# A fused attention and expert kernel on one core: the first tile's last products in other banks, and a new order of work

**Profile.** How to read it: one execution, slowest core, us unless ns; L and a number is a source line. 1 busy time by engine, 2 the same in 40 slices (tenths; PEclk the granted TensorE clock), 3 DMA queues, 4 the chain that set the end, 5 groups by cost and what they waited for, 6 DMA issues and landing times.

```text
span 78.0 us, 1538 instructions
## 1 busy us (share of the span) xinstructions
PE 70.9 (91%) x452; PEld 44.7 (57%) x452; DVE 58.7 (75%) x221; ACT 58.1 (75%) x101; POOL 58.6 (75%) x83
## 2 busy tenths in 40 slices
PE   3999986999989999999999999999999999998800
PEld 1333532454525699877944455576586897894600
DVE  4488799889859949999999699989893995435330
ACT  4993999999379994899999979894954179434320
POOL 6972768583989799899898899688997606993900
PEclk9999999999999999999999999999999999999999
DMA  0699999999999999997616094798797689866265
GB/s 1 197 344 407 418 422 416 412 405 412 412 411 416 399 409 412 414 403 290 140 30 269 0 193 76 72 169 171 139 134 134 134 193 399 338 277 269 102 250 196
DMA packets 17096, 20.85 MB, mean 267 GB/s; under 512 B 12352, under 2 KB 12352, under 8 KB 17088
## 3 DMA queue, kind: packets, MB, share of 16 engines
q1 hardware_dynamic: 16944, 20.75, 79.5%
q10 hardware_dynamic: 144, 0.00, 0.1%
HBM read 13.67 MB, written 4.19 MB: 229 GB/s over the span
## 4 chain that ended last, share of the span: by engine, by line
PE 46%; DMA 21%; SPq 14%; DVE 11%; issue 2%; ACT 1%; ACTq 0%
DMA x_all<-in_x_dram 21%; PE bank L923 18%; SPq L201 9%; PE bank L1017 5%; PE bank L1005 5%; PE bank L1045 5%; PE bank L1047 4%; PE bank L1046 4%; SPq L198 3%; DVE x_all L694 3%; PE bank L1024 2%; DVE stats L649 2%; PE bank L1030 1%; PE bank L984 1%; DVE bank L749 1%
## 5 line engine op out<-in xcount | busy, mean ns | idle before, releaser
L923 PE MATMUL bank<-q,a1T 128*128 128x512 f16 x128 | 31.5, 379 | 0.6 <-issue 0.4
L308 POOL TENSOR_SCALAR q<-ctx_f,fixed,given 128x1024 uint8<-128x1024 f32 x16 | 19.1, 1198 | 5.0 <-DMA ctx_f<-in_ctx_dram 4.8
L923 PEld LDWEIGHTS bank<-q,a1T 128*128 128x128 f16 x128 | 11.6, 98 | 13.0 <-issue 2.1
L694 DVE SCALAR_TENSOR_TENSOR x_all<-bank,fixed,x_all 128x512 f32<-128x512 f32 x16 | 11.7, 743 | 1.6 <-PE bank L923 1.6
L649 DVE BATCH_NORM_STATS2 stats<-x_all 128x6 f32<-128x512 f32 x16 | 10.6, 685 | 2.5 <-DMA x_all<-in_x_dram 2.5
L348 POOL TENSOR_TENSOR x_all<-ctx_f,x_all 128x512 f32<-128x512 f32 x6 | 7.6, 1276 | 4.9 <-ACT ctx_f L522 4.7
L1068 PE MATMUL bank<-warm 128*128 128x512 f16 x29 | 9.7, 500 | 1.2 <-DVE warm L777 1.2
L483 ACT ACTIVATE unread<-x_all,ln 128x1024 bf16<-128x1024 f32 x8 | 9.1, 1142 | 1.4 <-DVE ln L703 1.4
L344 POOL TENSOR_TENSOR ctx_f<-bT,ctx_f 128x1024 f16<-128x1024 f32 x4 | 8.6, 2140 | 0.8 <-ACT ctx_f L514 0.7
L443 ACT ACTIVATE q<-x_all,shift,scale 128x512 uint8<-128x512 f32 x10 | 7.7, 809 | 1.9 <-DVE shift L673 1.1
L1005 PE MATMUL bank<-wT,x2T 128*128 128x136 f32 x64 | 8.7, 280 | 0.0
(11 more groups left out here) (124 smaller groups left out, 131.2 us busy)
## 6 DMA issues: line engine op xcount, KB each, us to landing
ctx_f<-in_ctx_dram SPq DMA_DIRECT2D x16, 512.0 KB, 14.5
x_all<-in_x_dram SPq DMA_DIRECT2D x7, 512.0 KB, 11.7
out_dram<-x_all SPq DMA_DIRECT2D x6, 512.0 KB, 4.4
out_dram<-x_all SPq DMA_DIRECT2D x4, 256.0 KB, 2.2
wT<-in_down_dram SPq DMA_DIRECT2D x1, 544.0 KB, 15.4
x_all<-in_x_dram SPq DMA_DIRECT2D x2, 256.0 KB, 3.7
bT<-in_up_dram SPq DMA_DIRECT2D x1, 512.0 KB, 16.2
ctx_f<-ctx_f SPq DMA_TRANSPOSE x8, 3.2
```

The costliest lines, as they stand in the source:

```text
L308: ts(low_bytes(q2[:, k, :]), ctx_f[:, n, :], r_s2, g_z2, ALU.mult, ALU.add).then_inc(q2_ready, 1)
L694: stt(out=x_half(t, h), in0=banks[MAIN[t][h]][:, :], scalar=s12, in1=x_half(t, h), op0=ALU.mult, op1=ALU.add, accum_out=col(SUM0 + h, t)). ...
L923: return nc.tensor.matmul(banks[MAIN[t][h]][:, :], a1T[:, t, k, :], q2[:, k, H * h:H * h + H], start=(k == 0), stop=(k == K - 1))
```

**Starting point.**

| | before |
|---|---|
| time, median of 3 runs | 79.88 us (79.83 to 79.93) |
| profiled execution, its own time | 79.82 us |
| span of the profile | 78.0 us |
| busy: PE | 70.9 us, 91% |
| busy: DVE, ACT, POOL | 58.7, 58.1, 58.6 us, 75% each |
| TensorE clock granted over the span | 1.00 |
| DMA moved | 20.85 MB |
| chain that ended last | PE 46%, DMA 21%, SP queue 14%, DVE 11% |

**Computes.**

```python
def fake_quant(x, scale, zp):                 # to whole numbers 0..255 and back
    q = jnp.clip(jnp.round(x / scale + zp), 0, 255)
    return (q - zp) * scale

def reference(x, ctx, s1, z1, s2, z2, route_w, A, Bw):
    # x: 2 x 512 x 1024, ctx: 2 x 1024 x 1024, 8 experts of rank 16
    x = x + jnp.matmul(fake_quant(layernorm(x), s1, z1), fake_quant(ctx, s2, z2))
    n = layernorm(x)
    logits = jnp.einsum('bsd,ed->bse', n, route_w)
    v, i = jax.lax.top_k(logits, 1)           # one expert for each row
    h = jnp.einsum('bsd,erd->bser', n, A)
    wh = (one_hot(i[..., 0], 8) * v)[..., None] * h
    return x + jnp.einsum('bser,eor->bso', wh, Bw)
```

**Patch.** The first tile's last products move from banks 0 and 1 to banks 2 and 3, like those of tiles 1 to 6, and the waits that guarded the old banks change with them. Three of the 24 filling products at TensorE's start go. On the load queue w is now ahead of the sixth tile of x, b goes from behind w to behind the third block of the second context matrix, and a few other loads change places. GpSimd makes the low part of b after the second matrix's blocks instead of before them, and the small offsets later. The lists of GpSimd, ScalarE, VectorE and TensorE get a new order. The split parts of the tiles' rows lie in other buffers, with a wait to match. The diff is cut to these parts; of the long lists it shows TensorE's middle in full.

```diff
-    WARM = 24
+    WARM = 21
...
+        SPLIT_AT = (0, 1, 2, 3, K)
+        SPLIT_T_AT = (4, 5, 6, 7, K + 1)
...
-        LORA = [(0, 1)] + [(2, 3)] * 6 + [(4, 5)]
+        LORA = [(2, 3)] * 7 + [(4, 5)]
...
# loads
             load_ctx(0, 0)
+            load_x(2)
             load_ctx(0, 1)
-            load_x(2)
...
+            load_x(4)
             load_ctx(0, 5)
-            load_x(4)
             load_ctx(0, 6)
             load_ctx(0, 7)
+            load_w()
             load_x(5)
-            load_w()
+            load_ctx(1, 0)
+            load_ctx(1, 1)
+            load_x(6)
+            load_ctx(1, 2)
             load_b()
-            load_ctx(1, 0)
-            load_x(6)
             load_x(7)
-            load_ctx(1, 1)
-            load_ctx(1, 2)
             load_ctx(1, 3)
...
             transpose_a1(5)
-            store(0)
             transpose_a1(6)
             transpose_high(3)
+            transpose_a1(7)
+            store(0)
             transpose_low(3)
-            transpose_a1(7)
# GpSimd (the offsets left out)
             newton(4)
             fold_w()
-            low_part_of_b()
             quantise_ctx(1, 0)
+            quantise_ctx(1, 1)
+            quantise_ctx(1, 2)
             newton(5)
-            quantise_ctx(1, 1)
-            quantise_ctx(1, 2)
+            newton(6)
             quantise_ctx(1, 3)
             quantise_ctx(1, 4)
-            newton(6)
             quantise_ctx(1, 5)
             quantise_ctx(1, 6)
             quantise_ctx(1, 7)
+            low_part_of_b()
             newton(7)
             scale_x2(3)
...
# ScalarE, high_part_of_x2
-                if t == SPLIT[0]:
-                    act.wait_ge(q2_ready, K)
+                act.wait_ge(q2_ready, max(K, SPLIT_T_AT[SPLIT.index(t)] + 1))
# ScalarE, from the fifth tile's quantisation on
             quantise_half(4, 0)
-            square_w()
+            quantise_half(4, 1)
             copy_x2T(0, 0)
+            row_sum(4)
+            copy_x2T(0, 1)
+            square(0)
+            copy_x2T(1, 0)
+            root(5)
+            copy_x2T(1, 1)
+            sums_of_w()
             high_part_of_b()
-            copy_x2T(0, 1)
-            root(5)
-            square(0)
-            sums_of_w()
-            quantise_half(4, 1)
-            copy_x2T(1, 0)
+            copy_x2T(2, 0)
             root(6)
+            copy_x2T(2, 1)
             square(1)
-            copy_x2T(1, 1)
+            evict_a1T(4)
             quantise(5)
-            copy_x2T(2, 0)
-            copy_whT(0)
-            copy_x2T(2, 1)
             centre(5)
             square(2)
...
# TensorE, own_banks (tiles 4 and on)
-                    pe.wait_ge(res_ready[0], h + 1)
+                    pe.wait_ge(x2T_ready, 2 * WHOLE.index(1) + h + 1)
# TensorE, lora
                 if t == 0:
                     pe.wait_ge(b_lo_ready, 1)
-                    pe.wait_ge(x2T_ready, 2 + h + 1)
+                    pe.wait_ge(lo_ready, h + 1)
...
# TensorE's list before, from block_product(3, 5)
-            block_product(3, 5); logits(0, 1); transpose_x2(1, 1); block_product(3, 6)
-            logits(1, 0); transpose_x2(2, 0); block_product(3, 7); transpose_wh(0)
-            transpose_x2(2, 1); logits(1, 1); transpose_a1(4, 0); lora(0, 0)
-            logits(2, 0); transpose_a1(4, 1); logits(2, 1); lora(0, 1)
-            block_product(4, 0); transpose_wh(1); block_product(4, 1); block_product(4, 2)
-            block_product(5, 0) ... block_product(5, 4); lora(1, 0)
# and after
+            logits(0, 1); block_product(3, 5); transpose_x2(2, 1); block_product(3, 6)
+            transpose_a1(4, 0); logits(1, 0); transpose_a1(4, 1); logits(1, 1)
+            block_product(4, 0); block_product(3, 7); block_product(4, 1); block_product(4, 2)
+            transpose_wh(0); block_product(4, 3); logits(2, 0); block_product(4, 4)
+            logits(2, 1); block_product(4, 5); transpose_wh(1); block_product(4, 6)
+            block_product(5, 0); block_product(5, 1); block_product(4, 7); block_product(5, 2)
+            block_product(5, 3); block_product(5, 4); lora(0, 0); block_product(5, 5)
+            transpose_wh(2); block_product(5, 6); lora(0, 1); block_product(5, 7); lora(1, 0)
...
```

More of the change, by code:

```diff
@@ L41, in build @@
     WHOLE = tuple(t for t in range(T) if t not in SPLIT)
-    LOW_ON_POOL = (3, 4, 5, 6)
+    LOW_ON_POOL = SPLIT
     ADD_ON_POOL = (4, 5, 6)
@@ L404, in _ @@
             quantise_ctx(1, 7)
+            take_offset(1)
+            low_part_of_b()
+            take_offset(2)
             newton(7)
             scale_x2(3)
+            take_offset(3)
             take_offset(4)
+            take_offset(5)
             low_part_of_x2(3)
-            take_offset(5)
+            take_offset(6)
+            take_offset(7)
             scale_x2(4)
-            take_offset(6)
             low_part_of_x2(4)
@@ L414, in _ @@
             low_part_of_x2(5)
-            take_offset(7)
             scale_x2(6)
@@ L608, in _ @@
             square(6)
+            root2(6)
+            high_part_of_x2(6)
             copy_whT(3)
-            root2(6)
+            copy_whT(4)
             copy_x2T(7, 0)
-            high_part_of_x2(6)
-            copy_whT(4)
             square(7)
@@ L617, in _ @@
             take(4, 1)
+            take(5, 0)
             copy_x2T(7, 1)
-            take(5, 0)
+            copy_whT(6)
             take(5, 1)
-            copy_whT(6)
             take(6, 0)
+            take(6, 1)
             copy_whT(7)
-            take(6, 1)
             take_last_quarter()
@@ L807, in _ @@
             newton(3)
-            split_rest()
             half_stats(4, 0)
@@ L811, in _ @@
             var_of(4)
+            split_rest()
             evict_a1T(3)
-            half_stats(5, 0)
             join(0, 0)
             join(0, 1)
+            half_stats(5, 0)
+            join(1, 0)
             half_stats(5, 1)
-            join(1, 0)
+            mean2(0)
             var_of(5)
             join(1, 1)
-            mean2(0)
+            join(2, 0)
             half_stats(6, 0)
@@ L823, in _ @@
             half_stats(6, 1)
-            join(2, 0)
+            join(2, 1)
+            var_of(6)
             variance2(0)
-            var_of(6)
-            join(2, 1)
+            scales_of_w()
+            half_stats(7, 0)
+            evict_a1T(4)
+            mean2(2)
             pick(0)
-            half_stats(7, 0)
+            half_stats(7, 1)
+            join(3, 0)
             variance2(1)
-            mean2(2)
-            join(3, 0)
-            split_whT(0)
+            pick(1)
             join(3, 1)
-            evict_a1T(4)
             mean2(3)
[L837 to L842, removed]
             variance2(2)
             var_of(7)
+            pick(2)
+            split_variance2(3)
+            split_whT(0)
+            join(4, 0)
             scale2(3)
+            join(4, 1)
             split_whT(1)
+            finish(0, 0)
+            mean2(4)
             low_part_of_w()
[L848 to L852, removed]
             split_variance2(4)
             join(5, 0)
+            scale2(4)
             join(5, 1)
-            scale2(4)
-            finish(1, 0)
+            finish(0, 1)
             mean2(5)
             split_whT(2)
+            finish(1, 0)
             join(6, 0)
+            split_variance2(5)
             finish(1, 1)
+            scale2(5)
             join(6, 1)
-            split_variance2(5)
+            gain2(3)
+            mean2(6)
+            pick(3)
+            split_variance2(6)
             gain2(4)
-            mean2(6)
-            scale2(5)
-            pick(3)
+            gain2(5)
+            scale2(6)
+            join(7, 0)
             finish(2, 0)
-            join(7, 0)
-            split_variance2(6)
+            join(7, 1)
+            mean2(7)
             split_whT(3)
-            scale2(6)
-            gain2(5)
             finish(2, 1)
             pick(4)
-            join(7, 1)
+            gain2(6)
             finish(3, 0)
             split_whT(4)
-            mean2(7)
             finish(3, 1)
             pick(5)
+            variance2(7)
             split_whT(5)
-            variance2(7)
-            gain2(6)
             pick(6)
@@ L897, in own_banks @@
                     pe.wait_ge(joined, 2 * 2 + h + 1)
-                    pe.wait_ge(x2T_ready, 2 * len([u for u in WHOLE if u < 2]) + h + 1)
+                    if 2 in WHOLE:
+                        pe.wait_ge(x2T_ready, 2 * WHOLE.index(2) + h + 1)
                 else:
-                    pe.wait_ge(res_ready[0], h + 1)
+                    pe.wait_ge(x2T_ready, 2 * WHOLE.index(1) + h + 1)
             def transpose_a1(t, h):
@@ L1077, in _ @@
             fill(2)
+            block_product(0, 0)
             transpose_a1(0, 1)
             fill(3)
-            block_product(0, 0)
             transpose_a1(1, 0)
@@ L1084, in _ @@
             transpose_a1(1, 1)
```

(88 more changed lines are left out.)

27 lines of the change are left out of this document (12 added, 15 removed).

**Outcome.** The kernel now needs 1.2% more time.

| | before | after |
|---|---|---|
| time, median of 4 runs each | 79.91 us (79.83 to 80.29) | 81.01 us (80.66 to 81.12) |
| ratio after / before | | 1.0119 [1.0093, 1.0144] |
| profiled execution, its own time, and span | 79.82 and 78.0 us | 80.98 and 79.2 us |
| busy: PE | 70.9 us, 91% | 69.8 us, 88% |

The kernel became slower by 1.2%. The ratios leave out executions in a slower state of the chip (further down one of 83.46 us and one of 81.29). TensorE has 1.1 us less busy time, three fills among it, in a span that is 1.2 us longer: it stands still somewhere. In the listing after, the lines stand three or four numbers higher than in the listing before (L927 is the old L923, L1028 the old L1024). The first view is the page of after: head, TensorE's busy time, and the shares of the chain that ended last.

The account below looks back on a forecast made before the run. The prediction took loads to bound the start and TensorE everything from about 22.5 us. Closing gaps gains at most some 0.9 us, new waits leave 0.4 net: 79.88 - 0.4 = 79.5 us, range 78.7 to 80.4.

Parts of the forecast that it names:

- TensorE sets the end from 22.5 us on: From about 22.5 us TensorE's instructions follow almost without a gap until the last pick's chain; loads set what comes before.
- the three fills less bring nothing: TensorE's start, before 10 us: no gain, since products with the eighth context block wait for its load and GpSimd's quantising.
- up to 0.9 us of gaps would close: TensorE after 22.55 us: same work, so the gain is at most its gaps, some 0.9 us; net 0.4 after new waits.
- the gaps between 33 and 36 us: TensorE around the first tile's early pick and last products: about 0.3 us lost at two products, 0.1 or more after transposes.
- the wait for a tile of x on VectorE: VectorE waited 1.08 us for a tile of x, with the first tile's pick and last products standing early behind it.
- few smaller ones: Further small TensorE gaps, not listed singly, counted with the named gaps into the gain of at most some 0.9 us.
- the fifth tile's transposes would wait for a copy behind the rounding of b: New TensorE wait taking back part of the gain: the copy stands behind b's rounding, which lands later; no size given.
- the strongest way to the other side: Sixth tile's centred operand arrives late by transposing transfer; its earlier products stall 0.5 us beyond the gain: 80.4 us; slower overall 0.27.
- new waits take part of it back: TensorE in the new order: new waits, the fifth tile's transposes named, reduce the gain of some 0.9 us to 0.4 net.

**Why the prediction was wrong.**

The kernel took 81.01 us where 79.5 was forecast, slower by a ratio of 1.0119 [1.0093, 1.0144] against the kernel before.

**The main cause.** TensorE stands still for 1.61 us, from 54.34 to 55.95 us, at the fourth tile's logits (their low part), because the transposing transfer that brings this low part is late: it lands at 55.90 where it landed at 52.57 before. It was issued 1.85 us later, and it flew 5.18 us instead of 3.70. In its flight lay a transfer of 16 KB of instructions, which came at 51.35 and took 1.47 us, and a store of 512 KB was issued just ahead of it. Runs that only split some filling products at the start into smaller ones, with the same work, moved the instruction transfer to 47.3 us. With eight split, the low part flew 3.84 us, the store still ahead of it, and stopped TensorE no more, the kernel took 80.49 us (ratio 1.0057 [1.0028, 1.0086]), and the transfer that now had the instructions in its flight, the fourth tile's high part, took 4.59 us instead of 3.04 and stopped TensorE for 0.92 us. With six split and the store moved to the end as well, the high part was hit in the same way (4.55 us, a stop of 0.89) and the low part, free of both, flew 3.26 us. In all nine runs of the new order the high part was issued from the same place: it flew 3.03 to 3.04 us in the five where no instruction transfer came into its flight and 4.55 to 4.60 in the four where one did.

How the 1.61 us divide is worked out, not run. TensorE reached these products at about 54.2. The later issue with a flight of 3.26 us gives 50.72 + 3.26 = 54.0, no stop; with the 3.84 us behind the store it gives 54.6, a stop of some 0.4. So about 1.2 us need the instruction transfer. The store may have its part in them: by the packets of the trace, the store's 4 KB packets were served one after another until 54.45, and twenty packets of 256 bytes, the size that the transposing transfers move, had begun between 53.22 and 53.61 and all ended at 54.78 to 54.81.

**What it was not.** With the store alone moved away the kernel took 81.05 us: the low part was in time, but the eighth tile's transposing transfer ahead of it flew 4.90 us with the instructions in it, and TensorE waited 1.00 us there. Since the instruction transfer had moved too, to 52.08, this does not show what the store did in the changed kernel. With the store moved away on top of eight split fills the time stayed (80.47 against 80.49 us). The store lengthens the flight by some 0.6 us (3.84 with it, 3.26 without, neither with an instruction transfer); what of that would reach the time with no other stop was not measured. GpSimd's lateness is no cause by itself either: with its offsets behind the low part, that part was ready 1.0 us earlier and the kernel took 81.22 us, since SyncE was then at the eighth tile's transfer and the store.

**Point by point.**

- That TensorE sets the end from 22.5 us on: it held for the kernel before, but not throughout for the kernel after. There the chain that ended last ran, from 36 to 56 us, through VectorE, ScalarE, SyncE's queue and the late transfer, and TensorE waited 1.61 us at its end.
- That the three fills less bring nothing, since the loads set the start: right for the start. The products with the eighth context block began at 22.31 us with 21 fills and, with the store last, at 22.39 with 24. But the number of fills also goes with the moment of the instruction transfers. With 24 fills on top of the store moved away the kernel took 80.64 us instead of 81.05, and the instruction transfer in the eighth tile's flight had come at 51.56 instead of 52.08.
- That up to 0.9 us of gaps would close, about 0.4 after new waits: the gaps between 33 and 36 us did close, and the wait for a tile of x on VectorE went from 1.08 us to nothing. But the sum was too large. The gaps that the prediction read from the rows came to some 0.4 us, and the "few smaller ones" that made them 0.9 were not shown. From the first products with the eighth context block to the turn of the last pick the same 341 products took 49.02 us before and 50.54 after; less the stop of 1.61 that is 48.93. So without the stop the new order gained about 0.1 us there, not 0.4. In seven variants the same stretch less its stops was 48.8 to 49.1. The start at 22.31 instead of 22.55 is luck: in the variants it lay between 22.29 and 22.58. Whether the new order would be faster without the stop is not shown.
- That the fifth tile's transposes would wait for a copy behind the rounding of b: they did, for 0.30 us.
- That the strongest way to the other side was the sixth tile's operand: in the changed kernel that transfer landed at 40.59, some 0.1 us before its products, which began without a wait. It was close: with the store last, with the store behind the low part, and with GpSimd's offsets later, an instruction transfer near 38 us came into its flight, it took 3.63 to 3.80 us instead of 3.14, and TensorE waited 0.32 to 0.48 us. The form, a transposing transfer that comes late, was right; the stop that set the time was the fourth tile's.

**The step that failed** is "new waits take part of it back": it counted the wait for the copy, 0.30 us, and missed one of 1.61 at the fourth tile's low part. Beside it the gain was too large, 0.4 us net where some 0.1 was found. The low part had only 53.00 - 52.57 = 0.43 us of slack in the kernel before, and the change moved three things about it at once: GpSimd's offsets before it, a store and another transfer ahead of it in SyncE's list, and, with the shorter and reordered program, the instruction transfer. The first two can be read from the two kernels. The third cannot.

**What stays open.** That the 16 KB are TensorE's own program is inferred, from their moving when TensorE's list alone changed; but the transfer also moved by 0.7 to 1.1 us when only the store or GpSimd's offsets did. Each kernel was profiled in one execution, so whether the transfer comes at the same moment in all of them is not shown: with eleven fills split, six times lay between 80.39 and 80.59 us and four between 81.18 and 81.49. How much the store and the eighth tile's transfer ahead of the low part cost by themselves is open too. The kernel before had an instruction transfer in the same low part's flight and lost only some 0.5 us there (3.70 against 3.2); with it moved to 45.0 us by splitting thirteen fills, it kept its time (80.04 us, ratio 1.0003 [0.9978, 1.0028]). In both cases it came less than 1 us after the issue, where flights without a store lost little in all runs; why that is so is not shown.

**What to carry to other kernels.**

When an order of work is planned anew, list for each transfer that TensorE will wait for when it was issued, how long it flew and when its first reader comes, and keep more slack than the flight varies by: here 3.2 to 5.2 us for the same transfer. Look in the DMA view for the instruction queue: a 16 KB transfer late in the flight of a waited-for transposing transfer made it 1.5 to 1.9 us longer here, and it moved when the number of instructions changed. Splitting eight fills, with no change in the work, took the ratio from 1.0119 to 1.0057. Before blaming the neighbour in the list, move it away and see whether the wait goes or only changes its place.

**What the runs showed of the hardware.**

**Instruction transfers delay transposing transfers, and mostly when they come late in the flight.** A transposing transfer flew 3.0 to 3.4 us where no instruction transfer came in its flight or just before it and no store was still under way ahead of it. With a 16 KB instruction transfer it depended on the moment. Where that came less than 1 us after the issue, and no store was ahead, the flight took 3.3 to 4.0 us. Where it came 1.2 to 1.6 us after, it took 4.2 to 4.4, and 2.2 to 2.8 us after, 4.5 to 4.9, except for three that were hit 2.49 to 2.53 us after and landed at most 0.7 us later, after 3.05 to 3.12. With a store just ahead as well, two that were hit within 1 us took 4.80 and 5.18. The 8 KB transfers on the other instruction queue did the same on a smaller scale: 3.0 to 3.4 us where they came up to 1.3 us after the issue, 3.8 to 4.2 where they came 1.8 to 2.8 us after. The packet of 16 KB itself took 0.88 to 1.47 us. The Trainium skill, "DMA: Bandwidth & Descriptors", section "Queues, rings and completion order", says that each DMA engine takes turns between the queues that have work and drains a whole packet before it switches. The trace agrees in kind, since the instruction packet was served in the middle of the other transfer; a loss larger than the packet (4.90 against 3.05 us, with a packet of 0.88) does not follow from that sentence.

**An instruction transfer's moment changes with the program.** Splitting eight products, 24 more products and as many weight loads at the start with the same work, moved it from 51.35 to 47.34 us; splitting six, with the store moved, gave 47.34 as well, and splitting eleven 47.40. So it does not move in proportion.

**VectorE and GpSimd hold each other up.** A VectorE instruction on 64 columns took 1.09 us after and 0.28 before. It began at 45.03, while GpSimd was at an instruction from 44.85 to 46.05. Then GpSimd's three offsets, 0.34 us each elsewhere, took 2.01 from 46.16, while VectorE ran an instruction from 46.05 to 47.32: the first of them took 1.38. The Trainium skill, "SBUF — State Buffer", section "SBUF: two separate sides", says that a VectorE instruction with two inputs in SBUF and a GpSimd instruction that reads SBUF share a pair of ports, which the one that starts first holds to its end. The trace agrees: VectorE's instruction ended at 46.12, 0.07 us after GpSimd's, and the first offset ended at 47.54, 0.22 us after VectorE's.
